# A fused attention and feed-forward block: the opening reordered and its loads, moments and weight split halved

**Trace summary.** One profiled execution on the slowest core, in us unless ns is written; L12 is line 12 of the kernel. 1 busy time (PEld: TensorE's weight loads), 2 busy tenths in 40 slices (PEclk: granted clock), 3 DMA queues, 4 the chain that ended last, 5 costly groups with the idle time before them and its releaser, 6 DMA issues.

```text
span 1506.8 us, 25898 instructions
## 1 busy us (share of the span) xinstructions
PE 1465.9 (97%) x9914; PEld 783.7 (52%) x9914; DVE 898.0 (60%) x1716; ACT 1205.8 (80%) x1269; POOL 97.4 (6%) x193
## 2 busy tenths in 40 slices
PE   7899999999999999999999999999999999999997
PEld 6354555455554555555555545545555455554544
DVE  5537664576555765458654685547765576555654
ACT  2688788888888887888878878788788888888884
POOL 2000100010000100001000010000100001000000
PEclk9899999999999999999999999999999999999999
DMA  6442043510524105241063401443033510425100
GB/s 202 110 128 69 1 102 96 140 57 16 126 68 129 57 15 154 76 103 47 17 167 89 122 1 54 129 128 83 1 94 103 140 57 15 119 66 138 29 1 29
DMA packets 67436, 123.49 MB, mean 82 GB/s; under 512 B 12784, under 2 KB 14448, under 8 KB 66288
## 3 DMA queue, kind: packets, MB, share of 16 engines
q1 hardware_dynamic: 67312, 121.83, 29.6%
HBM read 79.84 MB, written 41.94 MB: 81 GB/s over the span
## 4 chain that ended last, share of the span: by engine, by line
issue 93%; POOLq 6%; POOL 1%; DVE 0%; DVEq 0%
POOLq L534 3%; POOL rs L520 1%; POOLq L510 1%; POOLq L526 1%; POOLq L519 0%; POOLq L528 0%; POOLq L524 0%; POOLq L522 0%; POOLq L219 0%; DVE part L772 0%; DVEq L219 0%; POOL ident L500 0%; POOL rat L529 0%; POOLq L504 0%; POOLq L503 0%
## 5 line engine op out<-in xcount | busy, mean ns | idle before, releaser
L562 ACT ACTIVATE attn<-scores 128x1024 f32<-128x1024 f32 x1024 | 991.3, 1023 | 228.4 <-PE scores L930 224.3
L949 PE MATMUL outs<-attn,V 128*32 128x512 f32 x4096 | 494.3, 600 | 0.0
L930 PE MATMUL scores<-QS,KS 64*128 64x512 f32 x2048 | 389.1, 453 | 13.0 <-ACT attn L562 7.5
L930 PEld LDWEIGHTS scores<-QS,KS 64*128 64x128 f32 x2048 | 163.1, 185 | 306.2 <-ACT attn L562 241.5
L949 PEld LDWEIGHTS outs<-attn,V 128*32 128x32 f32 x4096 | 107.2, 109 | 235.7 <-issue 235.6
L822 DVE TENSOR_TENSOR tmp<-fill,l2g 128x512 f32<-128x512 f32 x128 | 88.5, 692 | 89.8 <-PE fill L1014 81.8
L805 DVE SCALAR_TENSOR_TENSOR hid<-fill,ratq,fb1b 128x512 f32<-128x512 f32 x128 | 96.1, 751 | 77.0 <-PE fill L1005 72.1
L1021 PE MATMUL fill<-Wq,hgh 128*128 128x256 f32 x512 | 130.2, 292 | 1.8 <-DVE hgl L829 1.1
L987 PE MATMUL fill<-xp,W1h 128*128 128x512 f32 x384 | 128.2, 415 | 0.0
L1021 PE MATMUL fill<-Wq,hgl 128*128 128x256 f32 x512 | 124.9, 282 | 0.0
L1021 PEld LDWEIGHTS fill<-Wq,hgh 128*128 128x128 f32 x512 | 97.3, 190 | 19.0 <-issue 14.9
(11 more groups left out here) (112 smaller groups left out, 1339.0 us busy)
## 6 DMA issues: line engine op xcount, KB each, us to landing
QS<-q_scratch SPq DMA_DIRECT2D x256, 128.0 KB, 3.2
k_scratch<-kst SPq DMA_DIRECT2D x64, 256.0 KB
q_scratch<-qst SPq DMA_DIRECT2D x64, 256.0 KB
KS<-k_scratch SPq DMA_DIRECT2D x128, 128.0 KB, 3.2
KS<-k_scratch SPq DMA_DIRECT2D x256, 64.0 KB, 3.4
xin<-in_x SPq DMA_DIRECT2D x8, 1024.0 KB, 5.0
out_dram<-part SPq DMA_DIRECT2D x16, 512.0 KB, 2.7
w1raw<-in_W SPq DMA_DIRECT2D x1, 1024.0 KB, 7.2
```

What stands on the lines that cost most here:

```text
L562: nc.scalar.activation(attn_of(g)[:, 2 * hf:2 * hf + 2, :], SP[:, 2 * hf:2 * hf + 2, :], ACT.Silu).then_inc(s_silu, 1)
L930: ins = mm(SP[:, j, :], KS[rows, pair, t * P:(t + 1) * P], QS[rows, pair - c * PPC, h * HALF:(h + 1) * HALF], start=True, stop=True)
L949: ins = mm(OP[32 * j:32 * j + 32, g // RUN % 2, :], V[:, t, c * HPC // 2 + j, o * DH:o * DH + 2 * DH], attn_of(g)[:, n, :], start=(o == 0 ...
```

**Starting point.**

| | before |
|---|---|
| median of the runs | 1507.88 us (1507.62 to 1508.97) |
| the profiled execution | 1508.56 us |
| its span in the profile | 1506.8 us |
| TensorE, ScalarE, VectorE, GpSimd busy | 97%, 80%, 60%, 6% |
| granted clock, 0:10, 10:20, 20:30 us | 1.00, 0.74, 0.92 |
| granted clock, 30:40, 40:50, 50:60 us | 0.93, 0.56, 1.00 |
| TensorE busy, 0:80 us | 64.47 us |
| TensorE busy, 80:160 us | 79.16 us |

**Reference program.**

```python
xn = layernorm(x)                                   # x: 8 x 1024 x 256
# attention: W1 256 x 1024, 16 heads of 16
u, v, q, k = split(silu(xn @ W1 + b1), 4)
attn = silu(q_h @ k_h.T) / 1024                     # no softmax
y = layernorm((attn @ v_h) * u, gamma, beta) @ W2 + b2
# feed-forward, ternary weights (scale = mean of |w|)
h = gelu(layernorm(xn, g1, b1f) @ tern(w1).T + fb1)
f = layernorm(h, g2, b2f) @ tern(w2).T + fb2
out = x + y + f
```

**Change tried.** The first x is loaded in two halves, with their moments and rstd by halves. GpSimd runs one power ahead of all data and clears V before the first rstd instead of behind it. `OPENING` places `xt.1` ahead of `xn.2` and `xt.2` ahead of `xn.3`; the second normalized pair has a buffer of its own (`tmp`). W1 is split by halves of its columns, q and k first, between the steps. VectorE waits for the biases only ahead of `v.0`. The first loads of stacked Q (those with o = 0) are issued by ScalarE behind `xt.2`. The sums of |w| on ScalarE stand behind `v.1` and `q.0.1`, and V is placed behind the first silu group. The first warm-up of TensorE is 26 products, not 36.

```diff
-WARM = (36, 8)
+WARM = (26, 8)
-OPENING = parsed("ln1 xn.0 xn.1 xt.0 xn.2 xt.1 k.0.0 q.0.0 xn.3 xt.2 v.0 xt.3 v.1 k.0.1 q.0.1 v.2 v.3 vs.0")
+OPENING = parsed("ln1 xn.0 xn.1 xt.0 xt.1 xn.2 k.0.0 q.0.0 xt.2 xn.3 v.0 xt.3 v.1 k.0.1 q.0.1 v.2 v.3 vs.0")
+        def normed_of(x, i):
+            return tmp[:, :].rearrange("p (j n) -> p j n", j=2) if (x, i) == (0, 1) else normed[:, :, :]
 # SyncE
-                sp.dma_start(xin[:, :, :], xv[b, :, :, :]).then_inc(s_x, 16)
+                for ts in (slice(0, T // 2), slice(T // 2, T)) if b == 0 else (slice(0, T),):
+                    sp.dma_start(xin[:, ts, :], xv[b, :, ts, :]).then_inc(s_x if ts.stop == T else s_xh0, 16)
...
-                    load_q(0, 0, h, o)
+                    if h or o:
+                        load_q(0, 0, h, o)
 # GpSimd
+            nc.gpsimd.tensor_tensor(rs1[:, 0:T // 2], epst[:, 0:T // 2], mhalf[:, 0:T // 2], ALU.pow)
...
+                for hf in range(2) if b == 0 else ():
+                    ts = slice(hf * T // 2, (hf + 1) * T // 2)
+                    pool.wait_ge(s_mv1, hf + 1)
+                    nc.gpsimd.tensor_tensor(rp1[:, ts], mv1[:, ts, 1], epst[:, ts], ALU.add)
+                    pool.drain()
+                    nc.gpsimd.tensor_tensor(rs1[:, ts], rp1[:, ts], mhalf[:, ts], ALU.pow).then_inc(s_rs1, 1)
...
-            pool.wait_ge(s_const, 2)
+            nc.gpsimd.memset(V[:, :, :, :], 0.0).then_inc(s_const, 1)
+            pool.wait_ge(s_const, 3)
             step(0, "ln1")
-            nc.gpsimd.memset(V[:, :, :, :], 0.0).then_inc(s_const, 1)
 # ScalarE
                         silu_group(b, g)
+                        if b == 0 and g == 0:
+                            act.wait_ge(s_const, 3)
+                            step(0, "vs", 0)
...
+            def load_first_q():
+                act.wait_ge(s_qw, WROTE)
+                qv = qd[0].rearrange("(e w) r n -> e r w n", e=2)
+                for e in range(2):
+                    for at_row in (0, QROWS):
+                        act.dma_start(QS[e * TERMS + at_row:e * TERMS + at_row + QROWS, 0::2, 0:HALF].bitcast(F32),
+                                      qv[e, :, 0::2, 0:HALF]).then_inc(s_qst[0][0], 16)
...
             for s in OPENING:
-                if s[0] == "vs":
-                    act.wait_ge(s_const, 3)
-                step(0, *s)
-                if s[0] == "q":
-                    sum_of_abs(s[2])
+                if s[0] != "vs":
+                    step(0, *s)
+                if s == ("xt", NP // 2):
+                    load_first_q()
+                if s in (("v", 1), ("q", 0, 1)):
+                    sum_of_abs(int(s[0] == "q"))
 # VectorE
-            step(0, "ln1")
-            split_w1(False)
-            dve.drain()
-            split_w1(True)
-            dve.wait_ge(s_b1, 32)
             for s in OPENING:
-                if s != ("ln1",):
-                    step(0, *s)
+                if s == ("v", 0):
+                    dve.wait_ge(s_b1, 32)
+                step(0, *s)
+                if s == ("xn", 1):
+                    split_w1(0, 1)      # high part of the q and k columns
+                elif s == ("xt", 1):
+                    split_w1(1, 1)      # their low part
+                elif s == ("xn", 2):
+                    split_w1(0, 0)      # the u and v columns
+                elif s == ("q", 0, 0):
+                    split_w1(1, 0)
 # TensorE
-                if s == [s for s in OPENING if s[0] in ("k", "q", "v")][0]:
+                if s == ("k", 0, 0):
                     warm_up(WARM[1])
                     pe.wait_ge(s_w1s, 1)
+                elif s == ("v", 0):
+                    pe.wait_ge(s_w1s, 2)
```

More of the change, by code:

```diff
@@ L339, in hybrid_block_kernel @@
         s_x = sem("x_loaded")
+        s_xh0 = sem("first_half_of_first_x_loaded")
         s_norm = sem("normed_pair")
@@ L513, in input_rstd @@
             def input_rstd(b):
[L517 to L520, removed]
+                for hf in range(2) if b == 0 else ():
[4 more added lines that the diff above has]
+                    nc.gpsimd.tensor_tensor(rs1[:, ts], rp1[:, ts], mhalf[:, ts], ALU.pow).then_inc(s_rs1, 1)
+                if b:
+                    pool.wait_ge(s_mv1, b + 2)
+                if b:
+                    nc.gpsimd.tensor_tensor(rp1[:, 0:T], mv1[:, :, 1], epst[:, 0:T], ALU.add)
+                    pool.drain()
+                    nc.gpsimd.tensor_tensor(rs1[:, 0:T], rp1[:, 0:T], mhalf[:, 0:T], ALU.pow).then_inc(s_rs1, 1)
                 nc.gpsimd.tensor_tensor(rp1[:, T:2 * T], rp1[:, 0:T], epst[:, 0:T], ALU.mult)
@@ L641, in _, with split_w1 @@
             V_ = nc.vector
-            def split_w1(rest):
-                if not rest:
+            def split_w1(part, half):
+                cols = slice(half * 2 * D, (half + 1) * 2 * D)
+                if part == 0:
                     dve.wait_ge(s_w1, 16)
-                    V_.tensor_copy(W1h[:, :, :], w1raw[:, :, :])
+                    V_.tensor_copy(W1h[:, :, cols], w1raw[:, :, cols])
                 else:
-                    V_.tensor_tensor(W1l[:, :, :], w1raw[:, :, :], W1h[:, :, :].bitcast(F32),
+                    dve.drain()
+                    V_.tensor_tensor(W1l[:, :, cols], w1raw[:, :, cols], W1h[:, :, cols].bitcast(F32),
                                      ALU.subtract).then_inc(s_w1s, 1)
@@ L725, in norm_pair @@
             def norm_pair(x, i):
-                if i:
+                if i and (x, i) != (0, 1):
                     wait_filled(dve, x, ("xt", i - 1))
@@ L731, in norm_pair @@
                     t = 2 * i + j
-                    ins = V_.tensor_scalar(normed[:, j, :], xin[:, t, :], mv1[:, t, 0:1], rs1[:, t:t + 1],
+                    ins = V_.tensor_scalar(normed_of(x, i)[:, j, :], xin[:, t, :], mv1[:, t, 0:1], rs1[:, t:t + 1],
                                            ALU.subtract, ALU.mult)
@@ L835, in step @@
                 elif kind == "ln1":
+                    if x == 0:
+                        for hf in range(2):
+                            dve.wait_ge(s_x if hf else s_xh0, 16)
+                            ts = range(hf * T // 2, (hf + 1) * T // 2)
+                            stats([[xin[:, t, :]] for t in ts], st1[:, ts[0]:, :], mv1[:, ts[0]:, :], s_mv1)
+                        return
                     dve.wait_ge(s_x, 16 * (x + 1))
@@ L840, in step @@
                     if i == 0:
-                        dve.wait_ge(s_rs1, x + 1)
+                        dve.wait_ge(s_rs1, x + 2 if x else 1)
+                    elif i == NP // 2 and x == 0:
+                        dve.wait_ge(s_rs1, 2)
                     norm_pair(x, i)
@@ L977, in step @@
                             ins = nc.tensor.transpose(bank[:, c * PAIR + j * P:c * PAIR + (j + 1) * P],
-                                                      normed[:, j, c * P:(c + 1) * P], ident[:, :])
+                                                      normed_of(x, i)[:, j, c * P:(c + 1) * P], ident[:, :])
                 elif kind in ("k", "q", "u"):
```

**After the run.** About level: a run takes 0.18% less time than it did.

| | before | after |
|---|---|---|
| median of 20 runs each, taken together | 1508.91 us (1507.17 to 1512.31) | 1506.24 us (1504.92 to 1507.46) |
| ratio, 95% interval | | 0.9982 (0.9976 to 0.9988) |
| the profiled execution, its span | 1508.56, 1506.8 us | 1506.00, 1504.2 us |
| first K product starts | 21.36 us | 14.36 us |
| fourth copy of x starts | 29.05 us | 28.59 us |

The change makes the kernel 2.67 us (0.18%) faster. The seventh group is taken as the mark of the opening's end, since the last setup products stand ahead of it. What is gained there, 2.26 us, is what the span gains, 2.6 us, but for a few tenths. The "fourth copy of x" is ScalarE's copy of the fourth transposed part of x; the second K product waits for it.

What follows compares the result with a forecast made beforehand. The prediction took TensorE, 97% busy, to bound the steady part and a chain of hand-offs the opening. Its terms 0.5 + 3.3 + 1.5 = 5.3 us saved gave 1502.6 us, range 1499.0 to 1505.4 us.

Steps and rivals of the forecast that it cites:

- The steady part is untouched: After the opening: TensorE stays 97% busy, so what the opening saves or loses reaches the end one for one.
- The first K product starts near 14.4 us: Front part: first rstd near 9.3 us, half of W1 split before it; 7 us earlier than 21.36 us.
- The write of q takes 7.4 us to land: Middle: ScalarE waits for it before Q's loads; fourth copy of x at 28.5 us, 0.5 us gained.
- The second K, Q and V products follow it as before: Middle, behind the fourth copy of x: these products follow as before, with no size given.
- The halved clock of 38 to 48 us should mostly go with that idle time: End of the opening: it goes with TensorE's idle time for Q's loads, some 1.5 us more saved.
- The wait of 3.28 us for Q's loads: Before the first scores: TensorE no longer idles for these loads; setup chain on VectorE starts 3.8 us earlier.
- V's placing behind the first silu group falls into slack: End of the opening: V's placing, 1.15 us, falls into slack.
- its way to a slower kernel: Opening: q's write some 4 us later, second half at 1.2 GHz, second silu delayed; 1509.5 us; chance of slower 0.05.
- the likeliest case: Whole kernel: 5.3 us saved, 1502.6 us; chance of faster by over 0.2% 0.80.

Runs made afterwards that it cites:

- the kernel with 24 dummy products: 16 dummy TensorE products before the second K product and 8 between the first score groups, added to the changed kernel: 1503.42 us.
- runs with 30 dummy products: 30 dummy TensorE products put before the second K product, added to the changed kernel: 1507.60 us.

**Why the prediction was wrong in its size.**

The forecast was 5.3 us saved (1502.6 us, range 1499.0 to 1505.4 us); 2.67 us were. The main cause of so small a gain is one wait. ScalarE waits for the write of q to land before it issues the loads of Q, and its next copy of x (the fourth, which the second K product needs) stands behind that wait. Of the 7.00 us won at the first K product 0.46 us are left at that copy; some 4.1 us of the loss are this wait's, and the idle time that the wait makes for TensorE halves the clock of the products behind it. With the Q loads issued by SyncE again, and all else of the change kept, the kernel took 1501.48 us, the seventh group of scores (the end of the opening) started 7.39 us earlier than before the change, and the first scores started at 32.25 us, not 37.43 us. The forecast had this wait, and at its right size. It missed by two terms of the clock, which are the fourth and fifth step below.

- The steady part is untouched, so that the opening's gain reaches the end: right but for a few tenths. The seventh group of scores came 2.26 us earlier, the span was 2.6 us shorter.
- The first K product starts near 14.4 us, 7 us earlier: 14.36 us, with luck in it, as two errors cancelled. GpSimd's first power was taken to cost 1.9 us more for being the first. In the kernel after, the very first one (four columns) took 1.02 us and the next 1.01 us, and the first rstd (the factor that normalizes x) came at 8.02 us, not 9.3 us. From there to the K product the forecast left 5.1 us; 6.34 us passed, in which VectorE normalizes, splits x and splits its half of W1 until 14.31 us.
- The write of q takes 7.4 us to land and the fourth copy of x then gains 0.5 us: right, 7.37 us and 0.46 us. But not all of the lead goes to that wait. With the issue of the loads moved behind the second K copy, the fourth copy started at 24.45 us instead of 28.59 us, as soon as its transposes were done. So about 4.1 us are the wait's. The other 2.4 us were lost ahead of it: TensorE idled there for 2.88 us until the other half of W1 was split and ran the first V products at 1.2 GHz, which the forecast did not see and which cost nothing only because the wait was longer.
- "The second K, Q and V products follow it as before": this step failed, as a term put at nothing. They followed 3.94 us of TensorE idle, the clock fell to 1.2 GHz about 1 us after their start, and K and Q took 4.40 us where they took 2.74 us before the change. With 16 dummy products in that idle time they took 2.84 us, and the kernel 1504.88 us. So the first scores moved by 2.30 us and the setup chain on VectorE (scales and ternary weights) by 3.09 us, not 3.8 us.
- "The halved clock of 38 to 48 us should mostly go with that idle time, some 1.5 us more": this step failed too. The wait of 3.28 us for Q's loads went, the clock stood at 1.2 GHz from 42 to 48 us nevertheless. The short idle times between the first groups of scores suffice: with eight dummy products in those as well, 16 products with V took 1.92 us instead of 3.64 us and the kernel 1503.42 us.
- V's placing behind the first silu group falls into slack: the profile agrees up to the seventh group, as V placed ahead delayed the setup chain by 1.44 us and that group by nothing. The timed runs with V placed ahead, 1507.33 us, are 1.09 us above those of the change, so the new place probably gains about that; this stays open.

The sum with the terms as measured: the second K product starts 0.61 us earlier, it and the Q product take 1.66 us longer, the wait of 3.28 us is gone, and the term for the clock of 38 to 48 us is nothing. That makes 2.23 us; 2.26 us were measured at the seventh group. The forecast named idle time at halved clock as its way to a slower kernel, but put the price of it at zero in the likeliest case.

**What to carry to other kernels.**

An engine that issues a transfer behind a semaphore blocks all that its stream holds behind that wait; put the wait where nothing urgent follows, or on an engine that only issues transfers, before counting what the earlier issue saves. When idle time is moved on TensorE, price it twice: its length, and the products behind it at the lower clock, taken from rows at that clock. A gain in front is worth what the last hand-off lets through, so follow it to the first product of the steady part.

**What the runs showed of the hardware.**

The granted clock fell at different points of an idle time. In the kernel after it read 1.00 through the idle 26 to 30 us, 0.76 in 30 to 32 us and 0.50 in 32 to 34 us, so it fell about 1 us after TensorE's work had resumed at 30.06 us. In the kernel before it fell within the idle time ahead of the first scores, which start at 39.73 us:

```profile
38.00:40.00 2.00, 0.28 (x2) 0.31 (x4) 0.00 (x0) 0.97 (x2) 0.00 (x0) 0.66 0.95 170
```

A clock that had fallen only at 39.73 us would have left a mean of 0.93 in this stretch, not 0.66. In two kernels it also stood low in 68 to 72 us, at a mean of 0.57 and 0.68, though TensorE was busy for all of that time. Before it, in 64 to 68 us, TensorE had been busy 2.96 of 4 us; but in the kernel before it was busy only 2.70 of 4 us there and the clock kept 1.00, so these rows do not tell what lets the clock fall. Such a fall is dear: the kernel with 24 dummy products was 6.18 us ahead of the kernel before at the seventh group (62.68 less 56.50), and 4.6 us in the span. It may be a part of the 3 us by which runs of one kernel differ: of the eleven runs with 30 dummy products the fastest (1505.34 us) had the highest mean clock, 0.998, and the slowest (1508.46 us) the lowest, 0.994. But among the twenty runs of the change time and mean clock do not go together (1504.92 us at 0.993, 1507.46 us at 0.994), so this is not shown.

Some of GpSimd's operations took longer beside VectorE's work on W1. Timeline of the kernel before:

```profile
9.18 1.20 DVE L647 CAST W1h<-w1raw 128x2048 fp32r<-128x2048 f32 x1
9.35 1.09 POOL L518 TENSOR_TENSOR rp<-mv,epst 128x8 f32<-128x8 f32 x1 [7.72 <-DVE mv L722]
10.45 2.29 DVE L649 TENSOR_TENSOR W1l<-w1raw,W1h 128x2048 fp32r<-128x2048 f32 x1
...
14.22 0.20 POOL L521 TENSOR_TENSOR rp<-rp,epst 128x8 f32<-128x8 f32 x1
```

The addition on eight columns took 1.09 us beside the cast of W1 and ended with it (10.44 and 10.38 us), against 0.20 us for the product of the same shape at 14.22 us. The power of 3.67 us ran from 10.58 us, beside the subtraction that ended at 12.74 us, where the next one of that shape, with no such subtraction beside it, took 1.78 us. Not all of VectorE's work does this: in the kernel after, a power of four columns took 1.01 us beside the normalization of x and 1.02 us with VectorE idle. The Trainium skill, SBUF — State Buffer, section "SBUF: two separate sides", says that VectorE and GpSimd share a pair of ports, and that an operation of VectorE with two SBUF inputs, or in a two-port mode, or one of GpSimd, locks it for the whole instruction; the addition that ends with the cast and the power beside the two-input subtraction agree with it. This, and not a first-use cost, is the likelier reason for the 3.67 us, as the very first power of the kernel after cost nothing extra; no run here had a power of eight columns as the first.

Loads of Q issued by ScalarE from 27.67 to 30.13 us, while SyncE was issuing the second half of K's loads, were waited for until 35.40 us; issued by SyncE ahead of those, from 26.52 to 28.23 us, until 32.25 us. The Trainium skill, DMA: Bandwidth & Descriptors, section "Issuing engines are not separate DMA queues", says that transfers of all issuing engines interleave on the same 16 DMA engines and that a second issuer saves issue time only. These rows agree in so far as the second issuer brought the loads in no earlier. Whether the place in the order counted or the issuer they do not show, since both were changed at once.
